# v without its bias in the k loop, its copy on ScalarE, and the gather sets dealt out anew

## What was changed

- v is taken from PSUM without its bias, by a copy on ScalarE (`k_values`), where VectorE added the bias and wrote `v_row` before. ScalarE does it for tile t+1 between the square root of tile t and its copy of k.
- v's bias goes through the output projection once, ahead of the loops: two small DMAs bring it as columns, VectorE spreads them over 125 columns (`bv_wide`), TensorE multiplies them with `WprojT_sb` behind its first two table products, and VectorE adds the result to `bproj_bc`. TensorE waits there for VectorE (`bv_spread`), ahead of the transposes of `alT`.
- TensorE's `k_front` waits for the bias of q and k as well, and `k_back` for its v.
- The sets are dealt out 18, 23 and 11 instead of 20, 22 and 10 (k loop, q part, FFN loop).

```diff
--- before.py
+++ after.py
@@ -60,7 +60,7 @@
 CHUNKS = [(c * QT, min(QT, T - c * QT)) for c in range(-(-T // QT))]
 STEPS = 2 * QT
 PROJ = [(c, j, min(2, n - j)) for c, (t0, n) in enumerate(CHUNKS) for j in range(0, n, 2)]
-K_SETS, Q_SETS = 20, 42
+K_SETS, Q_SETS = 18, 41
 PAIRS = -(-T // 2)
 D_LEAD, D_LAST = 5, 14
 
@@ -157,8 +157,8 @@
              ("slot_lo", [P, T], BF16), ("order_f", [128, ST], F32),
              ("order_i", [128, ST], I32), ("order_p", [128, ST], F32)])
         WprojT_sb = sb("WprojT_sb", [128, 2, C])
-        WqkvT_sb, bqkv_bc, Fb, hp = region(
-            [("WqkvT_sb", [128, 2, 3 * C], F32), ("bqkv_bc", [P, 3 * C], F32)],
+        WqkvT_sb, bqkv_bc, bv_col, bv_wide, Fb, hp = region(
+            [("WqkvT_sb", [128, 2, 3 * C], F32), ("bqkv_bc", [P, 2 * C], F32), ("bv_col", [128, 2], F32), ("bv_wide", [128, 2, P], F32)],
             [("Fb", [128, 4, QT * P], F32)],
             [("hp", [P, 2, HID], F32)])
         bproj_bc = sb("bproj_bc", [P, C])
@@ -312,6 +312,7 @@
                                "k_kc", "k_acc"))
         k_qt, k_qT = stage("k_qt"), stage("k_qT")
         k_kd, k_qn, k_v = sem("k_kd"), sem("k_qn"), sem("k_v")
+        bv_spread, bv_turned = sem("bv_spread"), sem("bv_turned")
         sums_made, sums_turned, sums_kept, pairs_in, cross_in = (
             sem(s) for s in ("sums_made", "sums_turned", "sums_kept", "pairs_in", "cross_in"))
         (q_sum, q_sq, q_pair, q_f0, q_lin, q_T, q_tq, q_nr, q_nn, q_rn, q_y, q_pm, q_mo) = (
@@ -403,7 +404,9 @@
             sp.dma_start(base_row[:, :], row_bc(dst0, ET, 1)).then_inc(e_in, 16)
             sp.dma_start(WqkvT_sb[:, :, :], WqkvT.rearrange("(k p) n -> p k n", p=128)).then_inc(c_in, 16)
             sp.dma_start(WprojT_sb[:, :, :], WprojT.rearrange("(k p) n -> p k n", p=128)).then_inc(c_in, 16)
-            sp.dma_start(bqkv_bc[:, :], row_bc(bqkv, 3 * C, P)).then_inc(c_in, 16)
+            sp.dma_start(bqkv_bc[:, :], row_bc(bqkv, 2 * C, P)).then_inc(c_in, 16)
+            for k in range(2):
+                sp.dma_start(bv_col[:, k:k + 1], bass.AP(bqkv.tensor, bqkv.offset + 2 * C + 128 * k, [[1, 128], [1, 1]])).then_inc(c_in, 16)
             sp.dma_start(bproj_bc[:, :], row_bc(bproj, C, P)).then_inc(c_in, 16)
             sp.dma_start(temp_bc[:, :], row_bc(temp, H, P)).then_inc(c_in, 16)
             sp.dma_start(bg_bc[:, :], row_bc(bg, NE, P)).then_inc(c_in, 16)
@@ -635,6 +638,11 @@
                 act.wait_ge(k_rc.sem, k_rc.ago(t, 1))
                 act.activation(nrm[:, :], ss2[:, :], ACT.Sqrt).then_inc(k_nrm.sem, 1)
 
+            def k_values(t):
+                act.wait_ge(k_mm.sem, k_mm.done(t))
+                act.wait_ge(k_acc.sem, k_acc.ago(t, 3))
+                act.activation(v_row[:, t % 3, :], B[3][0:P, 0:C], ACT.Copy).then_inc(k_v, 1)
+
             def k_second(t):
                 act.wait_ge(k_kn.sem, k_kn.done(t))
                 act.wait_ge(k_kkv.sem, k_kkv.ago(t, 1))
@@ -671,9 +679,12 @@
             act.wait_ge(spans, 1)
             act.wait_ge(consts, 1)
             act.wait_ge(kkx_ones, 1)
+            k_values(0)
             k_square(0)
             for t in range(T):
                 k_root(t)
+                if t + 1 < T:
+                    k_values(t + 1)
                 k_second(t)
                 if t + 1 < T:
                     k_square(t + 1)
@@ -860,9 +871,12 @@
             dve.tensor_reduce(partsum[:, :], over(ident[:, :], 128, 8, [[1, NE], [32, 4], [8, 3]]), AX.XY, ALU.add)
             dve.tensor_reduce(gatesum[:, :], over(ident[:, :], 128, 0, [[1, NE], [32, 4]]), AX.X, ALU.add)
 
-            dve.wait_ge(c_in, 96)
+            dve.wait_ge(c_in, 128)
+            dve.tensor_copy(bv_wide[:, :, :], over(bv_col[:, :], 128, 0, [[1, 2], [0, P]])).then_inc(bv_spread, 1)
             link(dve.tensor_scalar(normfac[:, 0:H], temp_bc[:, :], SCALE, None, ALU.mult))
             link(dve.memset(normfac[:, H:], SCALE))
+            dve.wait_ge(bv_turned, 1)
+            link(dve.tensor_tensor(bproj_bc[:, :], B[3][0:P, 0:C], bproj_bc[:, :], ALU.add))
             dve.wait_ge(a_wT, 1)
             dve.tensor_copy(w0[:, :, :], over(B[7][:, :], P, 0, [[H, T], [1, H]])).then_inc(a_w, 1)
             dve.wait_ge(a_w, 1)
@@ -932,8 +946,6 @@
             def k_bias(t):
                 dve.wait_ge(k_mm.sem, k_mm.done(t))
                 dve.tensor_tensor(qk[:, t % 2, :], B[2][0:P, :], bqkv_bc[:, 0:512], ALU.add).then_inc(k_qkv.sem, 1)
-                dve.wait_ge(k_acc.sem, k_acc.ago(t, 3))
-                dve.tensor_tensor(v_row[:, t % 3, :], B[3][0:P, 0:C], bqkv_bc[:, 512:768], ALU.add).then_inc(k_v, 1)
 
             def k_sums(t):
                 dve.wait_ge(k_sq.sem, k_sq.done(t))
@@ -1297,6 +1309,10 @@
 
             a_product(0)
             a_product(1)
+            pe.wait_ge(bv_spread, 1)
+            for k in range(2):
+                ins = pe.matmul(B[3][0:P, 0:C], bv_wide[:, k, :], WprojT_sb[:, k, :], start=(k == 0), stop=(k == 1))
+            ins.then_inc(bv_turned, 1)
             for part in range(5):
                 pe.wait_ge(a_exp, part + 1)
                 for t in range(5 * part, 5 * part + 5):
@@ -1334,7 +1350,7 @@
                                     onehot[:, b, j, 0:WIN], start=False, stop=(j >= 4), skip_group_check=True)
                 ins.then_inc(g_quarter, 1)
 
-            pe.wait_ge(c_in, 96)
+            pe.wait_ge(c_in, 128)
 
             def q_turn(t, b, i):
                 pe.wait_ge(k_qn, t + 1)
@@ -1346,6 +1362,7 @@
 
             def k_front(t, b, i):
                 if t:
+                    pe.wait_ge(k_qkv.sem, k_qkv.done(t - 1))
                     pe.wait_ge(k_v, t)
                 for k in range(2):
                     pe.matmul(B[2][0:P, :], xnT_all[:, k, t * P:(t + 1) * P], WqkvT_sb[:, k, 0:512], start=(k == 0), stop=(k == 1))
@@ -1356,6 +1373,7 @@
 
             def k_back(t, b, i):
                 v = v_row[:, t % 3, :]
+                pe.wait_ge(k_v, t + 1)
                 pe.wait_ge(k_kkv.sem, k_kkv.done(t))
                 pe.wait_ge(k_kc.sem, k_kc.done(t))
                 for g in range(2):
```

## The program it belongs to

```python
qkv = (x @ Wqkv.T + bqkv)            # split into q, k, v, 8 heads of 32
v1 = concatenate([ones, v], axis=-1) # N = 3125
qn = normalize(q * scale) * (scale * temperature)
kn = normalize(k) * scale
vN = v1 / N
kv_mod = einsum('bhni,bhnj,bhne->bhije', kn, kn, vN)
kv = einsum('bhnd,bhne->bhde', kn, vN)
vsum = sum(vN, axis=-2)
y = 0.5 * einsum('bhni,bhnj,bhije->bhne', qn, qn, kv_mod) + scale**2 * einsum('bhnd,bhde->bhne', qn, kv) + scale**4 * vsum
y_norm, y = y[..., :1], y[..., 1:]
y = y / y_norm                       # column 0 is what v1's ones gave
out = y @ Wproj.T + bproj
```

## Baseline

| | |
|---|---|
| median of 3 executions | 916.49 us (914.78 to 916.62) |
| the profiled execution | 918.75 us, span 916.9 us |
| TensorE (PE) busy | 800.7 us, 87% |
| VectorE (DVE) busy | 542.7 us, 59% |
| ScalarE (ACT) busy | 349.2 us, 38% |
| GpSimd (POOL) busy | 481.9 us, 53% |
| mean granted TensorE clock | 0.948 |

### Profiler output for the unedited kernel

One profiled execution on the slowest core, in us unless ns is written; L12 is line 12 of the kernel. 1 busy time (PEld: TensorE's weight loads), 2 busy tenths in 40 slices (PEclk: granted clock), 3 DMA queues, 4 the chain that ended last, 5 costly groups with the idle time before them and its releaser, 6 DMA issues.

```text
span 916.9 us, 19866 instructions
## 1 busy us (share of the span) xinstructions
PE 800.7 (87%) x7527; PEld 496.9 (54%) x7528; DVE 542.7 (59%) x1049; ACT 349.2 (38%) x760; POOL 481.9 (53%) x511
## 2 busy tenths in 40 slices
PE   0997899989886999999998997999999927999995
PEld 0374455545544434445353455556565516888884
DVE  6688899989896252553536357555555473333332
ACT  1554766656642344443433422342425411111110
POOL 6003777777777677777676654645500002444442
PEclk9998999999997899999999997999999966999998
DMA  9036555566557985556556454779824603544520
GB/s 231 24 97 181 163 161 161 162 163 165 160 162 181 281 247 161 159 157 164 158 140 161 125 138 122 240 221 294 255 92 146 223 23 116 185 145 149 173 71 1
DMA packets 62415, 145.74 MB, mean 159 GB/s; under 512 B 12596, under 2 KB 34440, under 8 KB 62202
## 3 DMA queue, kind: packets, MB, share of 16 engines
q0 software_dynamic: 32768, 103.58, 40.1%
q1 hardware_dynamic: 29562, 40.99, 15.2%
HBM read 125.35 MB, written 25.14 MB: 164 GB/s over the span
## 4 chain that ended last, share of the span: by engine, by line
PE 72%; DVE 10%; POOL 7%; issue 6%; DMA 2%; ACT 1%; DVEq 0%; POOLq 0%; SPq 0%; ACTq 0%
PE pairsum L1623 12%; PE pairsum L1537 9%; PE bank L1328 8%; POOL rows L546 7%; PE pairsum L1436 6%; PE bank L1446 5%; PE bank L1482 3%; PE bank L1546 3%; PE pairsum L1351 2%; PE bank L1611 2%; PE bank L1333 2%; PE bank L1456 2%; PE bank L1555 2%; PE pairsum L1364 1%; PE bank L1364 1%
## 5 line engine op out<-in xcount | busy, mean ns | idle before, releaser
L546 POOL DMA_INDIRECT rows<-table,src_sb x416 | 401.9, 966 | 244.5 <-issue 111.1
L1328 PEld LDWEIGHTS bank<-onehot,rows 128*128 128x128 bf16 x2016 | 79.2, 100 | 73.3 <-issue 60.4
L1328 PE MATMUL bank<-onehot,rows 128*128 128x72 bf16 x2016 | 94.9, 199 | 25.9 <-DVE wsum L915 16.6
L1623 PE MATMUL pairsum<-Wd_sb,hsT 128*128 x512 | 116.6, 381 | 0.1
L965 DVE TENSOR_TENSOR kkx<-bank,kd 125x4096 f32<-125x4096 f32 x25 | 110.3, 4413 | 0.3 <-ACT kd L642 0.3
L1623 PEld LDWEIGHTS pairsum<-Wd_sb,hsT 128*128 128x128 f32 x512 | 95.5, 192 | 12.3 <-issue 0.5
L1537 PE MATMUL pairsum<-W_sb,dxs 128*125 128x512 f32 x200 | 96.5, 608 | 0.0
L557 POOL DMA_INDIRECT hs<-hidden,order_i x32 | 33.1, 1035 | 105.3 <-DVE order_i L1227 95.9
L705 ACT ACTIVATE Fb<-pairsum 128x1000 f32<-128x1000 f32 (+1 forms) x56 | 48.2, 912 | 88.0 <-PE pairsum L1436 88.0
L563 POOL DMA_INDIRECT out<-so,order_i x32 | 33.0, 1030 | 75.9 <-DVE so L1254 75.9
L751 ACT ACTIVATE hsT<-bank 128x512 f32<-128x512 f32 x32 | 19.1, 597 | 140.2 <-PE bank L1611 140.2
(11 more groups left out here) (277 smaller groups left out, 1343.4 us busy)
## 6 DMA issues: line engine op xcount, KB each, us to landing
hidden<-h SPq DMA_DIRECT2D x25, 448.0 KB
Wd_sb<-in_Wd SPq DMA_DIRECT2D x8, 1024.0 KB
rows<-table,src_sb POOLq DMA_INDIRECT x416
table<-tb_all SPq DMA_DIRECT2D x12, 346.5 KB
x_all<-in_x SPq DMA_DIRECT2D x5, 560.0 KB
mixo<-in_x SPq DMA_DIRECT2D x5, 560.0 KB
hidden<-mixo SPq DMA_DIRECT2D x25, 112.0 KB
hidden<-h SPq DMA_DIRECT2D x25, 52.0 KB
```

Source lines behind the costliest of these rows:

```text
L546: pool.indirect_dma_start(out=rows[:, v // 4 % 2, m % SLOTS, :], out_offset=None, in_=table, in_offset=bass.IndirectOffsetOnAxis(ap=src_sb ...
L1328: pe.matmul(into[:, EP * c:EP * c + WIN], rows[:, b, j, low * C + 128 * c:low * C + 128 * c + 128], onehot[:, b, j, 0:WIN], start=(j == 0 ...
L1623: ins = pe.matmul(B[2 + b % 2][PART * j:PART * j + PART, 0:C], hsT[:, b % 2, k // 4, at_:at_ + PART], Wd_sb[:, k, ds(col[j], C)], start=(k ...
```

## Expected

The prediction took VectorE to set the k loop's pace, with GpSimd's gathers second, and TensorE that of the q part and FFN loop. Its terms, -8 - 5 + 5.5 + 4 = -3.5 us, gave 913.0 us, between 908.0 and 918.5 us.

## On the chip

New time over old: 0.9961, so close to no change.

The changed kernel took 913.93 us (median of 22 executions, 910.95 to 918.88) against 918.61 us for the kernel before (22 executions, 914.62 to 922.42): a ratio of 0.9961, 95% interval 0.9947 to 0.9975, so faster by 0.39% (the two medians alone give 0.9949, inside that interval). The profiled execution took 914.86 us, with a span of 913.1 us and a mean granted clock of 0.950.

What follows compares the result with a forecast made beforehand.

Steps and rivals of the forecast that it cites:

- VectorE's step: In the k loop, taking v's bias addition off VectorE saves 0.33 us in each of 25 steps, 8 us.
- the forecast's own way to a loss: k loop steps don't shrink, as ScalarE with its one-hot matrices becomes the limit: 921 us; chance of slower 0.13.
- Late gathered rows: In the k loop, 18 sets instead of 20 end TensorE's waits of about 3 us for gathers, saving 5 us.
- The start: Ahead of the loops, TensorE waits for VectorE's spread bias; transposes begin near 51.0 us, everything behind comes 4 us later.
- The moved sets: Two sets moved from the k loop into the q part and FFN loop cost TensorE 5.5 us there.
- The sum: Over the whole kernel, -8 - 5 + 5.5 + 4 = -3.5 us, giving 913 us; chance of faster 0.64.

## Review

### Why the time came out as forecast, though two terms of the sum didn't

**The main cause.** The kernel got faster because the k loop got 19.0 us shorter, of which 15.3 us were given back elsewhere. The k loop was held by two limits at once: VectorE's step, 7.68 us when undisturbed, and GpSimd's gathers, one every 1.25 us, 10.0 us for a set of 8. The stretch from the first to the last kn x kn product fell from 196.6 us to 179.0 us. With only the sets dealt out anew (18 in the k loop instead of 20) it fell to 186.3 us; with only v changed it stayed at 196.3 us. So the fewer sets opened the loop, and only then did the shorter VectorE step count, for another 7.3 us. With 18 sets the two limits lie close together: 180 us of gathers from 90.8 us on, where the first one starts, end at 270.8 us, and the last kn x kn product began at 272.06 us. With the first step's 1.4 us (from the first bias to the first product 6.18 us, before 7.53 us) the k loop gave 19.0 us. About 1.0 us of that 1.4 us goes with the late start and not with v: VectorE waits there for TensorE, 2.20 us before and 1.15 us after, and with the bias matmuls moved to where they make nobody late it waited 2.10 us and the first step took 7.13 us. Against it stood 9.25 us ahead of the loops and 6.1 us of moved gather work: 19.0 - 9.25 - 6.1 = 3.7 us, and the spans differ by 3.8 us. As it stands the whole change isn't shown to be faster than one of its parts: with only the sets dealt out anew the kernel ran at a ratio of 0.9941 (0.9919 to 0.9963) to the kernel before, with everything at 0.9961 (0.9947 to 0.9975). What the shorter VectorE step won, the place of the bias matmuls took back: with them moved behind the transposes the kernel ran at 0.9891 (0.9866 to 0.9917), clear of the sets alone.

**VectorE's step: 0.33 us for each of 25 steps, 8 us. Right in size, incomplete in mechanism.** The step went from 7.68 to 7.35 us, and ScalarE took the copy of v in 0.37 us with time to spare, so the forecast's own way to a loss, ScalarE as the new limit, didn't come. (The step of 8.06 us that the forecast read was one of the longer ones.) But the forecast added this term to the others as if it stood alone. Alone it is worth nothing: with the sets left at 20, 22 and 10 the steps of 7.35 us were eaten by waits for gathered rows, 17.4 us instead of 11.1 us, and the kernel was slower than before by 1.1% (ratio 1.0107, 1.0083 to 1.0131).

**Late gathered rows: 5 us. Too small; measured 10 us.** The forecast took the two longest waits on TensorE, of nine that come to 11.1 us. What they cost is read from the steps of VectorE: 24 undisturbed steps of 7.68 us are 184.3 us, so 12.3 us of the 196.6 us were lost to longer steps, of which about 2 us stayed when the sets alone were changed (186.3 us). The rest is the gathers' rate: 20 sets of 10.0 us need 200 us from the first gather, at 81.6 us, on, and that leaves 196.4 us from the first kn x kn product at 85.19 us. The rate was in the same trace, and would have given the term.

**The start: 4 us later. Too small by more than half; measured 9.25 us.** The forecast had the wait (transposes held back until the bias is spread, near 51.0 us) and 0.6 us for the matmuls, at the full clock. In the trace TensorE was idle for 3.24 us and the granted clock behind it was 0.50, the 1.2 GHz level, in all of the next 12.6 us, where the kernel before had 0.54 for 3.7 us and then 1.00. The bias matmuls took 2.0 us instead of 1.0 us, the transposes from their start to the next matmul 5.3 us instead of 2.8 us, and all that was left to the first product with the third pair of tiles 7.65 us instead of 6.3 us. That is 4.9 us by the clock beside 4.4 us of wait and work. The step of the forecast that failed is the silent one, that the work behind an idle stretch takes what it took before. (The clock fell near 50 us in the kernel before too, with TensorE busy, but behind the transposes; the wait put the bias matmuls and the transposes behind that fall.) Moving the same matmuls behind the transposes left a wait of 0.42 us and the transposes at 2.90 us; the bias then cost about 1.4 us, and the kernel ran at a ratio of 0.9891 (0.9866 to 0.9917) instead of 0.9961. The Trainium skill, TensorE: Matmul & The Clock Gate, Part 1, What's actually happening, has the low clock as the state of rest: "the default state is throttled, and activity releases the throttle". The trace agrees in part: 0.50 behind 3.24 us of rest, and 1.00 again near 63.9 us, after the PSUM-clearing matmuls of 512 columns. But with v changed alone the bias matmuls still ran at 1.00 (1.13 us) behind 3.23 us of rest, and in the kernel before the clock fell at 50.0 us though TensorE was busy.

**The moved sets: 5.5 us. Right.** Measured from the first copy of Mpair to the last gate logits, 451.0 us against 444.9 us, 6.1 us for one set more in each part. With the sets alone changed it was 3.7 us; what makes the difference of 2.4 us, which lies in the q part, wasn't looked into by a run. The changed kernel has a wait of 1.8 us for gathered rows early in the q part, that one 0.2 us. But in the three kernels that differ from the changed one only ahead of the loops the same stretch took 450.4 to 453.0 us, so single executions scatter by as much.

**The sum.** The gain of the k loop was taken 6 us too low and the loss at the start 5 us too low, so the forecast of 913 us met the 913.9 us by two errors that cancel. A reader should trust the direction, not the digits.

**What stays open.** In all seven kernels the clock falls once at this place, and these runs don't settle what sets the moment: within the transposes when TensorE's wait was filled with just enough matmuls (they took 3.39 us), behind them when it was filled with twice as many (2.89 us). Nor do they settle how long it stays low: about 3.4 us in the four kernels whose transposes ran at the full clock, and 6.8 to 13.7 us in the three where the fall came within the transposes or ahead of them.

### What to carry to other kernels

When a loop has two limits, take the pace of each over the whole loop before pricing a change: here 20 sets x 10.0 us against 24 steps x 7.68 us. Shortening the slack one gives nothing, and the two changes together are worth more than their parts. A small piece of one-time work belongs where nobody waits for it: the same two matmuls cost 9.25 us ahead of the transposes and 1.4 us behind them. And when a change makes TensorE idle, read the granted clock of the stretch behind it and price the work there at that clock.

### What the runs showed of the hardware that I had not expected

- With an idle stretch of 3.24 us on TensorE ahead of them, the bias matmuls, the transposes and the clearing matmuls took 4.9 us more by the granted clock: it was 0.50 for 12.6 us, and the transposes (25 of 8x8, 2.90 us at 1.00, the weight loads busy in 2.87 us of it) went to 5.41 us. With v changed alone the bias matmuls right behind the idle stretch still ran at 1.00 (1.13 us), and the clock fell as the transposes began (5.24 us); from the last table products to the next ones it lost 1.1 us less than the changed kernel (16.6 us against 17.7 us).
- The clock also fell where TensorE had not been idle: in the kernel before, at 50.0 us, right behind 25 transposes in which the profile has it fully busy. It came back to 1.00 in each kernel while the matmuls of 512 columns behind the transposes ran, or within 1 us of their end.
- In the k loop GpSimd issued its gathers one every 1.25 us (0.95 us busy and 0.30 us between) in all seven kernels, on the mean 1.26 to 1.28 us for the first 144, so 10.0 us or a little more for 8. In the q part it waited for TensorE in between, and the mean of the kernel before was 1.4 us (185 gathers in 265 us).
